# Layer-0 projection on eight cores: deeper row fetch, constants in the same block, grouped v products, compact v and derived far keys

**Trace summary.** One profiled execution on the slowest core, in us unless ns is written; L12 is line 12 of the kernel. 1 busy time (PEld: TensorE's weight loads), 2 busy tenths in 40 slices (PEclk: granted clock), 3 DMA queues, 4 the chain that ended last, 5 costly groups with the idle time before them and its releaser, 6 DMA issues. The chain is left out here.

```text
span 5095.2 us, 71314 instructions; the slowest of 8 cores (4977.4 to 5095.2 us)
## 1 busy us (share of the span) xinstructions
PE 4011.1 (79%) x22970; PEld 1764.1 (35%) x22970; DVE 2251.1 (44%) x3855; ACT 2204.1 (43%) x2528; POOL 648.5 (13%) x810
## 2 busy tenths in 40 slices
PE   0655456688888988992794688669699999999999
PEld 0322223233333333330342333333244444444444
DVE  0423333345455544551666663666233333333333
ACT  0344434567677776771113544454322222222222
POOL 2000000111111111110003442244100000000000
PEclk9977678789999898995897778777899999999999
DMA  6466665455555545446465112211331011101100
GB/s 137 133 170 164 166 172 146 159 178 164 160 186 160 184 158 183 152 136 154 133 218 130 44 42 60 98 36 43 98 106 36 26 39 40 40 32 40 40 32 30
DMA packets 348541, 563.78 MB, mean 111 GB/s; under 512 B 175032, under 2 KB 249784, under 8 KB 332920
## 3 DMA queue, kind: packets, MB, share of 16 engines
q1 hardware_dynamic: 322456, 432.33, 28.7%
q0 software_dynamic: 25728, 126.89, 8.9%
HBM read 377.79 MB, written 194.97 MB: 112 GB/s over the span
## 5 line engine op out<-in xcount | busy, mean ns | idle before, releaser
L857 ACT ACTIVATE b_ex<-b_sc 128x1024 bf16<-128x1024 f32 x1024 | 997.2, 1036 | 371.7 <-PE b_sc L746 129.0
L787 PE MATMUL b_oo<-b_ex,b_v 128*128 128x512 bf16 (+4 forms) x2528 | 681.5, 357 | 50.8 <-DVE b_ea L911 32.5
L1949 PE MATMUL g_pgu<-g_wg,g_xq 128*128 128x512 fp8e4 x2048 | 486.3, 380 | 28.4 <-DMA g_wu<-h_wu 24.4
L1949 PE MATMUL g_pgu<-g_wu,g_xq 128*128 128x512 fp8e4 x2048 | 485.0, 380 | 0.0
L2050 DVE TENSOR_TENSOR g_gu<-g_pgu,g_sg 128x512 f32<-128x512 f32 x256 | 176.8, 691 | 649.9 <-PE g_pgu L1949 624.7
L2011 ACT ACTIVATE g_sg<-g_pgu,g_sga 128x512 f32<-128x512 f32 x256 | 175.7, 687 | 634.5 <-PE g_pgu L1949 634.5
L1977 PE MATMUL g_pd<-g_wd,g_hT 128*128 128x512 fp8e4 x2048 | 449.2, 380 | 1.1 <-DVE g_hT L2028 1.1
L746 PE MATMUL b_sc<-b_q,b_k 64*128 64x512 bf16 (+3 forms) x2432 | 423.5, 365 | 29.9 <-DVE b_t L874 25.3
L329 PE MATMUL a_tpa<-sb_ident,a_xnb 128*128 128x128 bf16 x256 | 30.0, 290 | 351.0 <-ACT a_xnb L379 351.0
L1977 PEld LDWEIGHTS g_pd<-g_wd,g_hT 128*128 128x128 bf16 x2048 | 200.8, 98 | 244.2 <-issue 3.8
L1949 PEld LDWEIGHTS g_pgu<-g_wu,g_xq 128*128 128x128 bf16 x2048 | 200.7, 98 | 243.4 <-issue 3.0
(11 more groups left out here) (229 smaller groups left out, 6088.3 us busy)
## 6 DMA issues: line engine op xcount, KB each, us to landing
h_v<-a_v SPq DMA_DIRECT2D x64, 384.0 KB, 13.2
b_v<-h_v SPq DMA_DIRECT2D x32, 768.0 KB, 9.3
h_t<-b_rsb SPq DMA_DIRECT2D x32, 768.0 KB, 5.8
b_t<-h_t SPq DMA_DIRECT2D x32, 768.0 KB, 8.8
a_x<-x SPq DMA_DIRECT2D x32, 512.0 KB, 11.5
q_w<-wg POOLq DMA_DIRECT2D x16, 1024.0 KB, 11.8
h_k<-a_k SPq DMA_DIRECT2D x128, 128.0 KB, 3.3
q_w<-wu POOLq DMA_DIRECT2D x16, 1024.0 KB, 11.0
```

The source lines that it names most:

```text
L787: ins = pe.matmul(o_[:, a:b], tab[:, ci * 192 + 64 * h:ci * 192 + 64 * h + 128], ex[u % NA][:, h * 512 + a:h * 512 + b], start=(ci == 0), ...
L857: a.activation(ex[u % NA][:], sc[u % 2][:], AT.Exp, scale=0.125).then_inc(ex_ok, 1)
L1949: ins = pe.matmul(pgu[bank][:], xqT[G % 2][:, k * 512 + r * 128:k * 512 + (r + 1) * 128], w_[:, k * INNER + c * 512:k * INNER + (c + 1) * ...
```

**Old kernel.**

| what | before |
|---|---|
| median of three runs | 5090.33 us (5080.98 to 5096.88) |
| the profiled execution | 5097.04 us |
| its span, slowest core | 5095.2 us |
| spans of the eight cores | 4977.4 to 5095.2 us |
| TensorE busy, whole span | 4011.1 us (79%) |
| VectorE, ScalarE busy | 2251.1 us, 2204.1 us |
| moved by DMA | 563.78 MB, mean 111 GB/s |
| packets under 512 B | 175032 of 348541 |
| mean granted TensorE clock, slowest core | 0.886 |

**Reference program.**

```python
xn = _layernorm(x, axis=-1)
q, k, v = proj(Wq, bq), proj(Wk, bk), proj(Wv, bv)
idx = jnp.clip(pos[None, :] - pos[:, None], -MAX_REL, MAX_REL) + MAX_REL   # MAX_REL = 20
attn1 = jnp.einsum('bhqd,bhkd->bhqk', q, k)
attn2 = jnp.einsum('bhqd,qkd->bhqk', q, rel_k[idx])
attn = jax.nn.softmax((attn1 + attn2) / scale, axis=-1)
w1 = jnp.einsum('bhqk,bhkd->bhqd', attn, v)
w2 = jnp.einsum('bhqk,qkd->bhqd', attn, rel_v[idx])
s = (w1 + w2).transpose(0, 2, 1, 3).reshape(B, S, E) @ Wo.T + bo
x = x + s * _silu(_L0_ffn_ref(xn, L0_ffn_rhs))     # int8-quantized product of xn
```

**Patch.**

- The constants block is merged into phase_qkv: SyncE fetches rows first, then constants; the zeros go to HBM in pieces from a half-length zero tile, later, and nothing waits for them before the end of the phase.
- The two broadcast fetches of a row of rel_v to 128 partitions x 16 heads (rvt, rvu) are gone; VectorE adds a 64-wide tile with stride 0 over the heads instead.
- Wq and Wk come in four column pieces, each with a semaphore; Wv comes after them and is waited for by itself.
- Rows have five buffers and are fetched seven tiles ahead of the tile that is multiplied; a tile's deviation and inverse are taken one tile earlier.
- The v products of four tiles stand together behind the group's q, k and turns; the weight sums stand there too, six to a group.
- q and k0 are stored together (four staging buffers); k40 is no longer made or stored here. v0 and v40 are stored without their 64 columns of ones, once a group, in rows of 1 KB.
- In attention VectorE makes k40 from k0, and spreads compact v0 and v40 into the tables with ones, three new operations a pair, at units 41, 15 and 50 of the pair before.
- Zero fills of the attention phase write f32 in place of bf16.

The core of the diff:

```diff
-    buf("h_k0", [NSEQ, NPAIR, 128, T])
-    buf("h_k40", [NSEQ, NPAIR, 128, T])
-    buf("h_v0", [NSEQ, NPAIR, 128, NT * 192])
-    buf("h_v40", [NSEQ, NPAIR, 128, NT * 192])
+    buf("h_qk", [NSEQ, NPAIR, 128, 2, T])
+    buf("h_v", [NSEQ, NPAIR, 128, 2, T])
...
-                g.memset(zz[:], 0.0)
...
+                g.memset(t["one64"][:], 1.0).then_inc(c_zero, 1)
+                for r in range(4):
+                    for j, n in enumerate(("wq", "wk")):
+                        g.dma_start(out=w[j][:].rearrange("p (k c) -> p k c", c=D)[:, :, r * 256:(r + 1) * 256],
+                                    in_=d[n].ap().rearrange("p (k c) -> p k c", c=D)[:, :, r * 256:(r + 1) * 256]
+                                    ).then_inc(wqk_ld[r], 16)
+                for k in range(NK):
+                    g.dma_start(out=w[2][:, k * D:(k + 1) * D],
+                                in_=d["wv"].ap()[:, k * D:(k + 1) * D]).then_inc(wv_ld, 16)
+                g.memset(zz[:], 0.0).then_inc(c_zz, 1)
...
+
+                def load(g):
+                    if g >= NTILE:
+                        return
+                    if g >= NX:
+                        s.wait_ge(xnb_ok, g - NX + 1)
+                        s.wait_ge(xqb_ok, g - NX + 1)
+                    s.dma_start(out=xt[g % NX][:],
+                                in_=d["x"].ap()[g // NT, (g % NT) * 128:(g % NT + 1) * 128, :]).then_inc(x_ld[g % NX], 16)
+
+                load(0)
+                load(1)
+                s.dma_start(out=t["ident"][:], in_=d["ident"].ap()).then_inc(c_id, 16)
+                load(2)
+                load(3)
...
+                s.dma_start(out=vrow[0][:], in_=AP(d["bv"].ap().tensor, 0, [[0, 128], [1, D]])).then_inc(v_ld, 16)
+                for g in range(4, 7):
+                    load(g)
+                s.wait_ge(c_zz, 1)
                 for par in range(2):
                     for h in range(2):
-                        s.dma_start(out=d["h_t"].ap()[par, h], in_=zz[:, 0:TROW]).then_inc(c_bg, 16)
...
-            blk.sync(sp_prog)
...
-                    for j, n in enumerate(("wq", "wk", "wv")):
-                        g.dma_start(out=w[j][:, k * D:(k + 1) * D],
-                                    in_=d[n].ap()[:, k * D:(k + 1) * D]).then_inc(w_ld, 16)
...
-                def load(g):
-                    if g >= 3:
-                        s.wait_ge(xnb_ok, g - 2)
-                        s.wait_ge(xqb_ok, g - 2)
-                    s.dma_start(out=xt[g % 3][:],
-                                in_=d["x"].ap()[g // NT, (g % NT) * 128:(g % NT + 1) * 128, :]).then_inc(x_ld[g % 3], 16)
-
-                for g in range(3):
-                    load(g)
-                s.dma_start(out=vrow0[:], in_=AP(d["bv"].ap().tensor, 0, [[0, 128], [1, D]])).then_inc(v_ld, 16)
-                s.dma_start(out=rvt[:], in_=AP(relv, 40 * 64, [[0, 128], [0, 16], [1, 64]])).then_inc(v_ld, 16)
-                s.dma_start(out=rvu[:], in_=AP(relv, 0, [[0, 128], [0, 16], [1, 64]])).then_inc(v_ld, 16)
-                load(3)
-                load(4)
...
                 for G in range(NG):
                     sq, qt = G // 4, G % 4
+                    cols = slice(qt * 512, (qt + 1) * 512)
+                    load(4 * G + 7)
                     s.wait_ge(tb_ev, 4 * G + 4)
-                    s.dma_start(out=d["h_xq0"].ap()[sq, :, :, qt * 512:(qt + 1) * 512],
+                    s.dma_start(out=d["h_xq0"].ap()[sq, :, :, cols],
                                 in_=xqT[G % 2][:].rearrange("p (k c) -> p k c", c=512)).then_inc(xq_st[G % 2], 16)
                     for r in range(4):
-                        if 4 * (G + 1) + r + 1 < NTILE:
-                            load(4 * (G + 1) + r + 1)
+                        if r:
+                            load(4 * G + r + 7)
                         for p in (2 * r, 2 * r + 1):
                             n = G * 8 + p
-                            cols = slice(qt * 512, (qt + 1) * 512)
-                            s.wait_ge(ev_act, 3 * n + 1)
-                            s.dma_start(out=d["h_q"].ap()[sq, p, :, cols], in_=qst[n % 2][:]).then_inc(q_st[n % 2], 16)
-                            s.wait_ge(ev_act, 3 * n + 2)
-                            s.dma_start(out=d["h_k0"].ap()[sq, p, :, cols], in_=k0st[n % 2][:]).then_inc(k0_st[n % 2], 16)
-                            s.wait_ge(ev_act, 3 * n + 3)
-                            s.dma_start(out=d["h_k40"].ap()[sq, p, :, cols], in_=k40st[n % 2][:]).then_inc(k40_st[n % 2], 16)
-                        m = 4 * G + r
-                        ch = m % NT
-                        s.wait_ge(v_ev, 2 * m + 2)
-                        for dst, src, sem in (("h_v0", v0st, v0_st), ("h_v40", v40st, v40_st)):
-                            s.dma_start(out=AP(d[dst].ap().tensor, sq * NPAIR * 128 * NT * 192 + ch * 192,
-                                               [[NT * 192, 128], [128 * NT * 192, NPAIR], [1, 192]]),
-                                        in_=src[m % 2][:].rearrange("p (a b) -> p a b", b=192)).then_inc(sem[m % 2], 16)
-                n = NG * 8
+                            s.wait_ge(ev_act, 2 * n + 2)
+                            s.dma_start(out=d["h_qk"].ap()[sq, p, :, :, cols],
+                                        in_=qkst[n % NS][:].rearrange("p (j c) -> p j c", c=512)).then_inc(qk_st[n % NS], 16)
+                    s.wait_ge(v_ev, 8 * G + 8)
+                    for j in range(2):
+                        s.dma_start(out=AP(d["h_v"].ap().tensor, sq * NPAIR * 256 * T + j * T + qt * 512,
+                                           [[2 * T, 128], [256 * T, NPAIR], [1, 512]]),
+                                    in_=vst[G % 2][j][:].rearrange("p (a b) -> p a b", b=512)).then_inc(v_st[G % 2], 16)
+                for i in range(NS):
+                    s.wait_ge(qk_st[i], 16 * NG * 8 // NS)
                 for i in range(2):
-                    s.wait_ge(q_st[i], 16 * n // 2)
-                    s.wait_ge(k0_st[i], 16 * n // 2)
-                    s.wait_ge(k40_st[i], 16 * n // 2)
-                    s.wait_ge(v0_st[i], 16 * NTILE // 2)
-                    s.wait_ge(v40_st[i], 16 * NTILE // 2)
+                    s.wait_ge(v_st[i], 32 * NG // 2)
                     s.wait_ge(xq_st[i], 16 * NG // 2)
...
+                pe.wait_ge(c_id, 16)
                 for g in range(4):
                     flip(g)
-                pe.wait_ge(w_ld, 16 * 3 * NK)
                 for G in range(NG):
                     x_ = xnT[G % 2]
                     pe.wait_ge(ta_ev, 4 * G + 4)
                     for r in range(4):
+                        if G == 0:
+                            pe.wait_ge(wqk_ld[r], 32)
                         for p in (2 * r, 2 * r + 1):
                             for j in range(2):
                                 e = (G * 8 + p) * 2 + j
                                 if e >= 4:
-                                    pe.wait_ge(ev_act, 3 * (e // 2 - 2) + (1 if j == 0 else 3))
+                                    pe.wait_ge(ev_act, e - 3)
                                 for k in range(NK):
                                     ins = pe.matmul(pq[e % 4][:], w[j][:, k * D + p * 128:k * D + (p + 1) * 128],
                                                     x_[:, k * 512:(k + 1) * 512], start=(k == 0), stop=(k == NK - 1))
                                 ins.then_inc(qk_ok, 1)
+                        if 4 * (G + 1) + r < NTILE:
+                            flip(4 * (G + 1) + r)
+                    if G == 0:
+                        pe.wait_ge(wv_ld, 16 * NK)
+                    for r in range(4):
                         for hf in range(2):
                             i = (4 * G + r) * 2 + hf
                             if i >= 2:
...
-                            if n >= 2:
-                                a.wait_ge(q_st[n % 2], 16 * (n // 2))
-                            a.activation(qst[n % 2][:], pq[(2 * n) % 4][:], AT.Identity,
+                            if n >= NS:
+                                a.wait_ge(qk_st[n % NS], 16 * (n // NS))
+                            a.activation(qkst[n % NS][:, 0:512], pq[(2 * n) % 4][:], AT.Identity,
                                          bias=t["bq"][:, p:p + 1]).then_inc(ev_act, 1)
                             a.wait_ge(qk_ok, 2 * n + 2)
-                            if n >= 2:
-                                a.wait_ge(k0_st[n % 2], 16 * (n // 2))
-                            a.activation(k0st[n % 2][:], pq[(2 * n + 1) % 4][:], AT.Identity,
+                            a.activation(qkst[n % NS][:, 512:1024], pq[(2 * n + 1) % 4][:], AT.Identity,
                                          bias=t["bk0"][:, p:p + 1]).then_inc(ev_act, 1)
-                            if n >= 2:
-                                a.wait_ge(k40_st[n % 2], 16 * (n // 2))
-                            a.activation(k40st[n % 2][:], pq[(2 * n + 1) % 4][:], AT.Identity,
```

(184 more changed lines are left out.)

126 lines of the change are left out of this document (29 added, 97 removed).

**Outcome.** Change in run time: -8.4%.

| what | before | after |
|---|---|---|
| median of four runs | 5085.65 us | 4714.16 us (4636.26 to 4810.51) |
| ratio | 1 | 0.9162, 95% interval 0.9043 to 0.9282 |
| profiled execution, its span | 5097.04 us, 5095.2 us | 4709.07 us, 4707.6 us |

The account below looks back on a forecast made before the run. It took computation, 59 us a group, to bound the projection and TensorE to bound attention: 5090 - 369 + 24 - 10 = 4735 us, called 4750 because eight cores' transfers may stretch groups; range 4680 to 4850 us.

Parts of the forecast that it names:

- the term for attention: Attention: bound by TensorE, 137.46 of 160 us; lighter loads buy nothing, VectorE's new operations lose 24 us.
- The forecast for this: Projection: rows fetched early and broadcasts gone end it near 508 us instead of 877, 369 us off the path.
- The pace forecast for a group of four tiles: Projection: computation at 14.75 us a tile, 59 us a group, for seven groups; 45 us for the last.
- The start: Ahead of the first q products: four tiles turned and first weights there at about 50 us, 100 us earlier.
- The charge of 24 us: Attention: three in-order VectorE operations of 1 to 2 us can hold up a mask, 1.5 us a pair lost.
- The 10 us forecast where the attention phase starts: Start of the attention phase: 10 us gained, set against the 24 us loss in attention.
- The feared way to end slower: Weight sums and single compact-v buffer stall: groups 80 us, attention pairs lose 14 us each, about 5128 us; slower had 0.04.
- The prediction's ceiling of 248 GB/s: Projection transfers: 166 GB/s at a share of 0.67 means at most about 248 GB/s, 55 us for a group's 13.6 MB.

**Why the prediction was close in the projection and wrong in attention.**

The time came out at 0.916 (interval 0.904 to 0.928) of before, about 4659 us, where 4750 us was expected and no less than 4680. Direction and the main cause were right; the term for attention had the wrong sign.

The main cause of the outcome is the row fetch. Before, the fetch of a tile was issued at the moment VectorE wanted it, behind the stores of the tile ahead, so that a landing of about 13 us and the issue before it stood open in every tile: VectorE waited 431 us for rows in 714 us of projection on one core. With nothing changed but the fetch issued two tiles earlier, seven ahead in place of five, and five buffers in place of three, the wait fell to 2.6 us, the time from first to last q product from 700 to 467 us, and the kernel to 0.958 of before. How much of it is the order and how much the buffers was not tried.

The forecast for this was that the projection ends at 508 us in place of 877, 369 us off the path. It ended at 527 in place of 852 us in the mean of six cores (518 on the four of them with the higher clock), 325 us earlier. 25 us of the miss come of taking the end before, 877 us, from the slowest core. The other 19 are 7 at the start and 12 in the length, 470 us up to the last product against 458 forecast. The pace forecast for a group of four tiles, 59 us, was right for six of them (58 us); the first took 73 us, 31.7 us of which VectorE waited for rows on one core. So even the changed kernel was not free of that wait, which came to 95.5 us in its whole projection on this core.

The start was forecast 100 us earlier and came 91 us earlier (148 to 57 us). Dropping the two repeated fetches of rel_v alone gave 61 us of it, to 87 us. So the rest, some 30 us, is left to the merged block and the piecewise weights, which were not tried singly.

The step that failed is that attention is bound by TensorE and its lighter loads buy nothing, with 24 us of loss charged for VectorE's new operations. Attention got 105 us shorter, from 1351 to 1246 us, 129 us from what was forecast; that the projection gained 44 us less hid a part of this. TensorE was busy for 137 of 160 us before, but its stalls came once a head pair, in one place: SyncE issued 3 MB of tables for the next pair and behind them 192 KB and 16 KB that this pair needed at once. VectorE, in order, stood 8.9 us a pair for the 16 KB, TensorE 4.2 us for the 192 KB, and ScalarE stood idle ahead of its exponentials for 366 us in all on one core, 242 us after the change. Moving the two v loads (1.5 MB) of the unchanged kernel behind the small ones, with every byte kept, brought attention to 1277 us and the kernel to 0.987. Putting 1.5 MB back ahead of them in the changed kernel brought attention to 1366 us. What counts is what stands ahead of the small transfers, and the change halved that. The move alone gave 74 of the 105 us; where the other 31 come from was not shown. A mean busy share hid it; the list of waits over attention had it, as VectorE's wait for the sums (b_zc, 124.2 us) and TensorE's for the band (b_ab, 58.9 us). Which of the two waits costs more was not tried.

The Trainium skill, page "DMA: Bandwidth & Descriptors", section "Queues, rings and completion order", says that all DMAs issued by SyncE share one row of rings and that each DMA engine takes descriptors in ring order. By that rule a small load is begun on each DMA engine only behind what large ones have queued there; the traces agree, with 14.3 us to landing behind 3 MB and 7.2 us behind 1.5 MB for the same b_ab, 6.5 us with only the v loads moved and 14.8 us with 1.5 MB put back.

The charge of 24 us was wrong as well. The two table copies of a pair took 0.69 us each and k40 0.96 us, 2.3 us a pair, less than the three operations of 1 to 2 us that were assumed, and TensorE's wait for the masks in attention stayed at 17.1 us before and 18.0 us after on one core. The 10 us forecast where the attention phase starts came: from the last product of the projection to the first exponential it was 61 us before and 51 after. The stretch between attention and the feed-forward, 16 us shorter after the change, was shorter in every other kernel run here as well, by 8 to 15 us, also in the one with nothing changed but attention's loads (1360 us against 1368). So most of it is likely no effect of the change.

The feared way to end slower did not come: the single buffer for compact v held up VectorE once, for 5.8 us at the first pair, and groups took about 61 us in the mean, where 80 had been feared.

**What to carry to other kernels.**

Ask of every in-order DMA queue what small, urgent transfer stands behind bulk that is needed much later, and look for it in the list of waits of a phase even when the phase's main engine is 86% busy. A fetch belongs in the queue as many steps ahead of its use as landing and the stores before it take; here the program order had set its lead to nothing. Count that lead from the step that reads the row, as statistics taken a tile earlier use up a tile of it. When a change makes bulk loads smaller or later, count the small transfers that pass them, and check where the moved bulk collides next: here it was b_abs, whose wait rose from 21.9 to 64.6 us on one core when 1.5 MB was moved ahead of it.

**What the runs showed of the hardware that was not expected.**

- The granted clock followed the stalls. Attention ran at 0.92 before, 0.95 with the v loads moved, 0.97 after the change and 0.93 with 1.5 MB put back, on core 3; the same products were busy for 1218.50, 1184.60, 1174.97 and 1214.83 us. The full and the lower level are 2.4 and 1.2 GHz. So of the 125 us that attention gained on that core 44 us show as shorter busy time of the same matmuls. Around one stall of 4.6 us the granted clock was 1.00 ahead of it and 0.50 over the 6 us behind it, with products at 1.03 in place of 0.61 us, so such a stall costs more than its length.
- Bytes moved per busy time of the DMA engines depended on the pieces. With v stored in pieces of 192 bf16 (384 bytes), the projection of the kernel with the deeper fetch moved 248 GB/s at a share of 0.93, 267 at full share; with pieces of 512 bf16 the changed kernel moved 242 GB/s at 0.74, 327 at full share. The Trainium skill, page "DMA: Bandwidth & Descriptors", section "Specifications", gives 512 bytes as the least transfer for line rate; the two rows agree, though other parts of the traffic differ between them too. The prediction's ceiling of 248 GB/s, worked out from the old pieces, was too low for the new ones: over 120 to 148 us core 4 of the changed kernel moved 363 GB/s. Rates at full share are rough, as the share itself can read above 1 (1.12 at 237 GB/s over 20 to 53 us on core 3).
- A repeated read costs a piece for each repeat: without the repeats the kernel moved 3840 fewer packets on a core (344701 for 348541). The two fetches of rel_v, 2048 pieces of 256 bytes each, landed 41.7 and 91.5 us after issue on core 4 (up to 148.2 us on core 7 of the kernel with the deeper fetch). Each of the eight cores moved 80 to 135 GB/s with them (20 to 116 us) and 203 to 208 GB/s without (20 to 86 us).
